# Moving the ternary weight preparation behind the first attention, with its loads on another queue and its scaling on another engine

## The diff under test

The preparation of w1 and w2 moves, with its order unchanged, from before the loop over the sequences to the place between attention and FFN of the first one. Its chunks get a buffer `wtile` of their own and are loaded on GpSimd's queue, and the scaling of a chunk goes from VectorE to ScalarE. To make room, the buffers `scjunk`, `M_s`, `Rowo` and `sxm` go: their users take `scr_a` or `scr_b`, and the maxima of the FFN are transposed straight from the float32 `scr_d`, with a float32 identity.

```diff
-    scjunk = sb("scjunk", [P, D], F32)
-    M_s = sb("M_s", [P, 512], BF16)
-    Rowo = sb("Rowo", [P, 512], F32)
+    wtile = sb("wtile", [P, 2 * D], F32)
-    sxm = sb("sxm_s", [8, P], F32)
...
-    def ln_stats(src_ap, src_res, psum_src=False, extra_reads=()):
+    def ln_stats(src_ap, src_res, psum_src=False, extra_reads=(),
+                 junk=None, junk_res="scr_b"):
...
     def w_mean_pass(wh, ncols, col0):
...
-            xres = "xt%d" % (ich % 2)
-            xsl = xtile[:, (ich % 2) * D:(ich % 2) * D + D]
-            em.dma(SY, xsl, wh[:, ich * D:(ich + 1) * D], writes=(xres,))
+            xres = "wt%d" % (ich % 2)
+            xsl = wtile[:, (ich % 2) * D:(ich % 2) * D + D]
+            em.dma(GP, xsl, wh[:, ich * D:(ich + 1) * D], writes=(xres,))
...
     def tern_chunk(wh, ich, sw_col):
-        xres = "xt%d" % (ich % 2)
-        xsl = xtile[:, (ich % 2) * D:(ich % 2) * D + D]
-        em.dma(SY, xsl, wh[:, ich * D:(ich + 1) * D], writes=(xres,))
-        em.op(DV, lambda e, x=xsl, c=sw_col: e.tensor_scalar(
-            scr_a[:, :], x, st[:, c:c + 1], None, ALU.mult),
-            reads=(xres, "st"), writes=("scr_a",))
+        xres = "wt%d" % (ich % 2)
+        xsl = wtile[:, (ich % 2) * D:(ich % 2) * D + D]
+        em.dma(GP, xsl, wh[:, ich * D:(ich + 1) * D], writes=(xres,))
+        em.op(SC, lambda e, x=xsl, c=sw_col: e.activation(
+            scr_c[:, :], x, ACT.Copy, bias=0.0, scale=st[:, c:c + 1]),
+            reads=(xres, "st", "consts"), writes=("scr_c",))
         em.op(DV, lambda e: e.tensor_single_scalar(
-            scr_b[:, :], scr_a[:, :], 0.5, ALU.is_ge),
-            reads=("scr_a",), writes=("scr_b",))
+            scr_d[:, :], scr_c[:, :], 0.5, ALU.is_ge),
+            reads=("scr_c",), writes=("scr_d",))
         em.op(DV, lambda e: e.scalar_tensor_tensor(
-            tbf[:, :], scr_a[:, :], -0.5, scr_b[:, :],
+            tbf[:, :], scr_c[:, :], -0.5, scr_d[:, :],
             ALU.is_lt, ALU.subtract),
...
     for sq in range(NSEQ):
         em.region = "attn"
...
+        if sq == 0:
+            w_mean_pass(w1_h, CC * D, 16)
...
         em.region = "ffn"
         for i in range(NT):
             xsl = x2[:, i * D:(i + 1) * D]
-            ln_stats(xsl, "x2")
+            ln_stats(xsl, "x2", junk=scr_a, junk_res="scr_a")
...
-            em.op(DV, lambda e: e.tensor_copy(M_s[:, 0:BLK], scr_d[:, 0:BLK]),
-                  reads=("scr_d",), writes=("M",))
             for q4 in range(BT):
-                src = M_s[:, q4 * P:(q4 + 1) * P]
+                src = scr_d[:, q4 * P:(q4 + 1) * P]
...
-                    p, s, idb[:, :], start=True, stop=True),
-                    reads=("M", "consts"), writes=(pres,))
+                    p, s, idf[:, :], start=True, stop=True),
+                    reads=("scr_d", "consts"), writes=(pres,))
...
-                    sxm[0:BT, :], sxT[0:BT, :],
+                    scr_b[0:BT, 0:P], sxT[0:BT, :],
...
-                ln_stats(scr_d[:, :], "scr_d")
+                ln_stats(scr_d[:, :], "scr_d", junk=scr_a, junk_res="scr_a")
```

More of the change, by code:

```diff
@@ L279, in pe_transpose @@
             reads=(pres, "consts") + tuple(scres), writes=tuple(writes))
-    def ln_stats(src_ap, src_res, psum_src=False, extra_reads=()):
+    def ln_stats(src_ap, src_res, psum_src=False, extra_reads=(),
+                 junk=None, junk_res="scr_b"):
         rr = (src_res,) + tuple(extra_reads)
         rc_ = rr + ("consts",)
+        jk = scr_b if junk is None else junk
         if psum_src:
@@ L286, in ln_stats @@
                   reads=rr, writes=("st",))
[L287 to L294, removed]
-        else:
-            em.op(SC, lambda e, x=src_ap: e.activation(
-                scjunk[:, :], x, ACT.Copy, bias=0.0, scale=1.0,
+            em.op(SC, lambda e, x=src_ap, j=jk: e.activation(
+                j[:, 0:512], x[:, 0:512], ACT.Square, bias=0.0,
+                scale=1.0), reads=rc_, writes=(junk_res,))
+            em.op(SC, lambda e, x=src_ap, j=jk: e.activation(
+                j[:, 512:1024], x[:, 512:1024], ACT.Square, bias=0.0,
+                scale=1.0), reads=rc_, writes=(junk_res,))
+            em.op(DV, lambda e, j=jk: e.reduce_sum(st[:, 1:2], j[:, :], AX),
+                  reads=(junk_res,), writes=("st",))
+        else:
+            em.op(SC, lambda e, x=src_ap, j=jk: e.activation(
+                j[:, :], x, ACT.Copy, bias=0.0, scale=1.0,
                 accum_out=st[:, 0:1]),
-                reads=rc_, writes=("scjunk", "st"))
-            em.op(SC, lambda e, x=src_ap: e.activation(
-                scjunk[:, :], x, ACT.Square, bias=0.0, scale=1.0,
+                reads=rc_, writes=(junk_res, "st"))
+            em.op(SC, lambda e, x=src_ap, j=jk: e.activation(
+                j[:, :], x, ACT.Square, bias=0.0, scale=1.0,
                 accum_out=st[:, 1:2]),
-                reads=rc_, writes=("scjunk", "st"))
+                reads=rc_, writes=(junk_res, "st"))
         em.op(DV, lambda e: e.tensor_scalar(st[:, 2:3], st[:, 0:1], 1.0 / D,
@@ L405, in tern_chunk @@
             ALU.is_lt, ALU.subtract),
[L406 to L436, removed]
+            reads=("scr_c", "scr_d"), writes=("tbf",))
@@ L565, in build_nc @@
                     reads=("scr_a", xres), writes=("x2",))
+        if sq == 0:
+            w_mean_pass(w1_h, CC * D, 16)
+            w_scale_finish(16, 896, 22, 23)
+            em.op(DV, lambda e: e.tensor_scalar(
+                cwt[:, :], cwt[:, :], st[:, 23:24], None, ALU.mult),
+                reads=("cwt", "st"), writes=("cwt",))
+            for cc in range(CC):
+                tern_chunk(w1_h, cc, 22)
+                for dc in range(HC):
+                    src = tbf[:, dc * P:(dc + 1) * P]
+                    dst = qTw[:, dc * 512 + (cc % 4) * P: dc * 512 + (cc % 4 + 1) * P]
+                    pe_transpose(src, dst,
+                                 reads=("tbf",), writes=("qTw",))
+                if cc % 4 == 3:
+                    em.dma(SY, scr_ap(w1_s, cc // 4, HC * 512), qTw[:, 0:HC * 512],
+                           reads=("qTw",))
+            w_mean_pass(w2_h, HC * DH, 32)
+            w_scale_finish(32, 900, 40, 41)
+            for dc in range(HC):
+                for g in range(DH // D):
+                    tern_chunk(w2_h, dc * 4 + g, 40)
+                    for k in range(8):
+                        cc = g * 8 + k
+                        src = tbf[:, k * P:(k + 1) * P]
+                        dst = qTw[:, cc * P:(cc + 1) * P]
+                        pe_transpose(src, dst,
+                                     reads=("tbf",), writes=("qTw",))
+                em.dma(SY, scr_ap(w2_s, dc, CC * P), qTw[:, 0:CC * P],
+                       reads=("qTw",))
         em.region = "ffn"
@@ L727, in build_nc @@
                 em.op(DV, lambda e, r=q4: e.tensor_scalar(
-                    sxm[0:BT, :], sxT[0:BT, :],
+                    scr_b[0:BT, 0:P], sxT[0:BT, :],
                     idf[0:BT, r:r + 1], None, ALU.mult),
-                    reads=("sxT", "consts"), writes=("sxm",))
+                    reads=("sxT", "consts"), writes=("scr_b",))
                 em.op(TE, lambda e, p=ps_r: e.matmul(
-                    p, on8[0:BT, :], sxm[0:BT, :],
+                    p, on8[0:BT, :], scr_b[0:BT, 0:P],
                     start=True, stop=True),
-                    reads=("sxm", "consts"), writes=("pSB",))
+                    reads=("scr_b", "consts"), writes=("pSB",))
                 em.op(SC, lambda e, p=ps_r, q=q4:
```

## The computation

```python
def attn(x):                       # x is layernormed first
    q = x @ Wq.T + bq; k = x @ Wk.T + bk; v = x @ Wv.T
    scores = (q @ k.T) * D         # D[i,j] = 0.96875**(i-j) for i >= j, else 0
    return scores @ v

def act_quant(x):
    scale = 127.0 / clip(max(abs(x), axis=-1), 1e-5)
    return clip(round(x * scale), -128, 127) / scale
def weight_quant(w):
    scale = 1.0 / clip(mean(abs(w)), 1e-5)
    return clip(round(w * scale), -1, 1) / scale

def ffn(x):                        # x is layernormed first
    h = act_quant(x) @ weight_quant(w1).T
    h = silu(depthwise_conv1d(h, conv_w, conv_b))     # 3 taps over time
    return act_quant(h) @ weight_quant(w2).T

x = x + layernorm(attn(layernorm(x)))
x = x + layernorm(ffn(layernorm(x)))
```

## The kernel as it stood

| | |
|---|---|
| time, median of 2 runs | 8932.77 us (8927.38 to 8938.17) |
| profiled execution, its own time | 8926.67 us |
| its span on the slowest core | 8925.1 us |
| TensorE matmul busy | 4465.1 us (50%) |
| VectorE busy | 2337.4 us (26%) |
| ScalarE busy | 1459.7 us (16%) |
| GpSimd busy | 1.9 us (0%) |
| chain that ended last | PE 47%, DVE 17%, issue 17%, DMA 11%, ACT 7% |
| granted TensorE clock | 1.00 up to 1050 us, 0.50 to 0.55 after 1100 us |

### Profiler output for the unedited kernel

The page is one execution under the profiler, slowest core; times in us unless marked ns, Lnnn a source line. Parts: engine busy times, 40 slices in busy tenths (PEclk is TensorE's granted clock), DMA queues, the critical chain, the costliest instruction groups (busy, mean ns, idle before and its releaser), DMA issues.

```text
span 8925.1 us, 51056 instructions; the slowest of 8 cores (8907.0 to 8925.1 us)
## 1 busy us (share of the span) xinstructions
PE 4465.1 (50%) x10456; PEld 1092.5 (12%) x10456; DVE 2337.4 (26%) x3675; ACT 1459.7 (16%) x3353; POOL 1.9 (0%) x7
## 2 busy tenths in 40 slices
PE   2213566561536635636635665671546546536635
PEld 0001111110111101101101111110111111101101
DVE  1442110114250250250240101114341250250250
ACT  2213101113210201201201001103210310210201
POOL 0000000000000000000000000000000000000000
PEclk9999855555555555555555555555555555555555
DMA  3442101100001001001001101000001001001001
GB/s 79 134 146 95 47 31 40 45 12 0 24 19 38 29 19 40 31 19 38 29 19 52 36 36 46 33 24 0 19 19 38 33 14 39 32 19 38 30 17 38
DMA packets 61774, 334.85 MB, mean 38 GB/s; under 512 B 7737, under 2 KB 7874, under 8 KB 39618
## 3 DMA queue, kind: packets, MB, share of 16 engines
q1 hardware_dynamic: 56466, 308.52, 9.8%
q10 hardware_dynamic: 4608, 16.78, 0.5%
q0 software_dynamic: 432, 6.29, 0.4%
HBM read 298.01 MB, written 39.85 MB: 38 GB/s over the span
## 4 chain that ended last, share of the span: by engine, by line
PE 47%; DVE 17%; issue 17%; DMA 11%; ACT 7%; DVEq 1%; ACTq 0%; SPq 0%; POOLq 0%
PE pA L635 8%; PE pB L635 8%; DMA wring<-w_s 6%; PE pO L771 3%; PE pS L771 3%; PE pP L771 3%; PE pA L473 3%; PE pB L473 3%; DMA xtile<-w 2%; PE pS L274 2%; PE pO L553 2%; DVE scr_b L751 2%; DVE hq L755 2%; PE pA L520 2%; DVE scr_a L742 2%
## 5 line engine op out<-in xcount | busy, mean ns | idle before, releaser
L635 PE MATMUL pA<-kT,wring 128*128 128x257 bf16 (+1 forms) x2048 | 777.8, 380 | 559.5 <-DMA wring<-w_s 290.6
L635 PE MATMUL pB<-kT,wring 128*128 128x257 bf16 (+1 forms) x2048 | 777.3, 380 | 267.3
L274 PE MATMUL pS<-idb_s,tbf 128*128 128x128 bf16 x1024 | 267.0, 266 | 1069.2 <-DVE tbf L604 441.8
L660 DVE SCALAR_TENSOR_TENSOR scr_b<-hstr,cw_s,scr_a 128x512 f32<-128x512 f32 x256 | 192.4, 751 | 1663.9 <-ACT scr_a L656 1646.7
L304 DVE TENSOR_SCALAR st<-st 128x1 f32<-128x1 f32 x128 | 19.7, 154 | 2205.6 <-ACT scjunk L300 2202.2
L771 PE MATMUL pA<-hq,wring 128*128 128x512 bf16 x256 | 149.8, 585 | 698.8 <-DVE hq L755 698.8
L771 PE MATMUL pS<-hq,wring 128*128 128x512 bf16 x512 | 299.0, 584 | 156.0 <-DMA wring<-w_s 81.9
L771 PE MATMUL pO<-hq,wring 128*128 128x512 bf16 x512 | 299.1, 584 | 154.9 <-DMA wring<-w_s 80.8
L771 PE MATMUL pP<-hq,wring 128*128 128x512 bf16 x512 | 299.0, 584 | 154.8 <-DMA wring<-w_s 80.7
L778 ACT ACTIVATE hq<-pA 128x512 bf16<-128x512 f32 x8 | 4.8, 598 | 2254.2 <-PE pS L771 2254.2
L473 PE MATMUL pA<-xlT,wring 128*128 128x512 bf16 x512 | 301.3, 588 | 136.2 <-DMA wring<-aw_s 64.8
(11 more groups left out here) (134 smaller groups left out, 4369.1 us busy)
## 6 DMA issues: line engine op xcount, KB each, us to landing
wring<-w_s SPq DMA_DIRECT2D x128, 1024.0 KB, 4.9
xtile<-w SPq DMA_DIRECT2D x128, 512.0 KB, 3.9
wring<-aw_s SPq DMA_DIRECT2D x24, 2048.0 KB, 8.1
xtile<-x SPq DMA_DIRECT2D x64, 512.0 KB, 3.7
w_s<-qTw SPq DMA_DIRECT2D x16, 1024.0 KB, 4.8
y<-scr_b ACTq DMA_DIRECT2D x32, 512.0 KB, 2.7
aw_s<-tbf SPq DMA_DIRECT2D x24, 256.0 KB, 2.0
wring<-wq POOLq DMA_DIRECT2D x1, 2048.0 KB, 16.7
```

Of the source, the lines that this page charges most:

```text
L274: em.op(TE, lambda e, s=src_ap, p=ps_ap, i=ident: e.matmul(p, s, i[:, :], start=True, stop=True), reads=tuple(reads) + ("consts",), writes ...
L635: e.matmul(o, l, r, start=(h == 0), stop=(h == HC - 1)),
L660: em.op(DV, lambda e, h=hs, c=c1c: e.scalar_tensor_tensor(scr_b[:, 0:BLK], h[:, 1:BLK + 1], c, scr_a[:, 0:BLK], ALU.mult, ALU.add), reads= ...
```

## A guess before measuring

No engine was taken as full where the change acts: chains of small waits bound weight preparation and FFN block ends. 43 + 45 + 38 = +126 us, a little taken off for overlap, gave 9,045 us, range 8,930 to 9,135.

## Timing with the edit

Run time stayed within half a per cent, up by 0.44%.

The changed kernel took 8975.54 us (median of 9 runs, 8963.62 to 8981.94), the kernel before 8937.46 us (median of 8): a ratio of 1.0044, 95% interval 1.0033 to 1.0055. It is slower, by about 38 us (0.4%).

What follows compares the result with a forecast made beforehand.

Steps and rivals of the forecast that it cites:

- Ternarizing, forecast +43 us: Weight preparation: the gap after the store goes, but scaling, compare and ternary write in series make a chunk 7.4 us; +43 us.
- the wait for the store: Ternarizing: a short wait for the store on top of four 7.4 us chunks, so that four take 31 us.
- Mean passes, forecast +45 us: Weight preparation's mean passes: slower loads on GpSimd's queue add 0.7 us for each of 64 chunks; +45 us.
- the 5.3 us for a load on GpSimd's queue: Mean passes: 512 KB estimated at 5.3 us, from 16.7 us for 2048 KB on that queue; SyncE's load took 3.9 us.
- Block ends, forecast +38 us: Ends of FFN blocks: float32 transposes of the maxima cost 45 us, less 7 us for the removed copy; +38 us.
- the count: Ends of FFN blocks: 64 transposes of the maxima were counted, all on the path to the second product.
- the unit price: Ends of FFN blocks: each transpose of the maxima takes about 0.7 us more in float32 than in bfloat16, weight loads included.
- The move to behind the attention and the shared junk buffers, forecast zero: Preparation's new place: only its first two loads can run under attention, so the move brings nothing; shared junk buffers cost nothing.
- The way to the other side: Ternarizing: scaling hides between evictions, chunks keep 4.9 us and gaps vanish, saving 140 us; with loads no slower, 8,830 us.
- The granted clock: Whole kernel: the clock may move, but attention's products ran at about the same rate at 1.0 and 0.5; given nothing.

## Review

### Why the prediction was right in its direction and wrong in its size

**The main cause.** The change joins two moves of opposite sign. The scaling of a ternary chunk on ScalarE, behind the eight evictions of the chunk before, costs 115 to 118 us; the weight loads on a queue of their own, no longer behind the stores, give back 72 to 75 us. Everything else in the change (the new place, the shared junk buffers, the float32 transposes) adds up to nothing that can be measured: without the two moves the ratio to before is 0.9997 (0.9988 to 1.0007). Timed, with queue and engine put back singly and together:

| weight loads on | scaling on VectorE | scaling on ScalarE |
|---|---|---|
| SyncE's queue | 8932.58 us | 9050.87 us |
| GpSimd's queue | 8860.21 us | 8975.54 us (the change) |

Across a row the engine costs 118.3 and 115.3 us, down a column the queue saves 72.4 and 75.3 us; the 3 us between them are within the scatter of the runs, so the two moves barely act on each other. Against the kernel before (8936.07 us), 115.3 - 72.4 - 3.5 = +39.4 us. And it is the place in ScalarE's order that costs, not the engine's speed: with the loads on GpSimd's queue and the scaling still on ScalarE, but issued one chunk ahead, in front of the evictions, the kernel took 8869.52 us, 106 us less than the change and 9 us more than with the scaling on VectorE.

The traces of the slowest cores say the same of the stage. Ternarizing is from the start of the first scaling of a weight's 32 chunks to the end of the last, the mean pass from its first reduction to the first scaling, both summed over w1 and w2:

| kernel | ternarizing, us | mean passes, us |
|---|---|---|
| before | 422.6 | 174.6 |
| SyncE's queue, VectorE | 418.3 | 167.7 |
| SyncE's queue, ScalarE | 546.9 | 172.7 |
| GpSimd's queue, VectorE | 336.3 | 186.7 |
| GpSimd's queue, ScalarE (the change) | 457.1 | 190.4 |
| GpSimd's queue, ScalarE one chunk ahead | 359.4 | 187.9 |

In ternarizing the scaling on ScalarE costs 128.6 us and 120.8 us, somewhat more than the 118 and 115 us timed. GpSimd's queue saves 82.0 us there (418.3 to 336.3, with the scaling on VectorE) and gives 19.0 us of it back in the mean passes.

**Ternarizing, forecast +43 us: the mechanism was right, the size half of it.** The forecast was that the load leaves the gap after the store, but that scaling, compare and ternary write then stand in series after the evictions, so that TensorE's pause grows from 1.7 to about 4.2 us and a chunk takes 7.4 us; with a short wait for the store, four chunks take 31 us in place of 28.3. The pause came out at 4.09 us and four chunks at 29.7 us, which is 4 x 7.4. So the step that was mis-sized is the wait for the store, 1.4 us in every four chunks: it all but vanished, since the store had nearly landed when TensorE's first transposes came. The first eviction began 0.5 us after them (1553.55 to 1554.06), where it is 0.4 to 0.7 us in the chunks without a store. 16 x (29.7 - 28.3) is 22 us, and the trace has the same: +34.5 us between the first and the last scaling of each weight (422.6 to 457.1), less 12.0 us at the turn from w1 to w2, which the forecast's 16 groups of four chunks include. There the time from w1's last scaling to w2's first reduction fell from 14.2 us (495.32 to 509.47) to 2.2 us (1690.46 to 1692.64), as w2's first load was no longer issued behind w1's last store but 13 us ahead of it. The scaling of 128x1024 took 1138 ns where about 1.2 us was estimated. The Trainium skill, "ScalarE: Activation LUTs", section "What ACT_TABLE_LOAD costs", gives 186 ns plus 0.833 ns a column, and some 93 ns for an operand that is a column; an estimate by that is 1132 ns, and the trace agrees.

**Mean passes, forecast +45 us: the step that failed was the 5.3 us for a load on GpSimd's queue.** It was drawn from one load of 2048 KB that took 16.7 us, but that load reads twice as many bytes as it writes and converts them to bfloat16 on the way; no run shows which of this makes it slow. A plain load of 512 KB landed after 3.6 us, as on SyncE's queue (3.6 to 3.7 us in the new place). With the scaling on VectorE in both, GpSimd's queue made the two mean passes 19.0 us longer (167.7 to 186.7), 0.3 us a chunk and not 0.7; over all cores and kernels they took 165 to 176 us with the loads on SyncE's queue and 186 to 190 us on GpSimd's. Against the kernel before, the change made them 15.8 us longer (174.6 to 190.4). The reductions of the changed kernel waited for loads as follows (count, shortest/median/longest ns; then us of waiting and times):

```profile
L357 DVE TENSOR_REDUCE st<-wtile x48: 1219/1220/1221, 1392.3 to 1783.0; 128x1 f32<-128x1024 f32 x48
its engine sat idle before it (us, times) until:
  DMA wtile<-w: 62.7, 48
```

and those of the kernel with queue and engine put back, on SyncE's queue:

```profile
L357 DVE TENSOR_REDUCE st<-wtile x48: 1219/1220/1221, 1385.9 to 1751.0; 128x1 f32<-128x1024 f32 x48
its engine sat idle before it (us, times) until:
  DMA wtile<-w: 48.3, 48
```

The 14.4 us between them over 48 reductions are the same 0.3 us. Most of it stands between the reduction that frees a buffer and the issue of the next load into it. On GpSimd's queue:

```profile
1400.55 1.22 DVE L357 TENSOR_REDUCE st<-wtile 128x1 f32<-128x1024 f32 x1 [1.10 <-DMA wtile<-w]
...
1402.32 0.53 POOL L129 DMA_DIRECT2D wtile<-w  x1 [2.06 <-DVE st L360]
```

and on SyncE's, with queue and engine put back:

```profile
1400.09 1.22 DVE L357 TENSOR_REDUCE st<-wtile 128x1 f32<-128x1024 f32 x1 [0.91 <-DMA wtile<-w]
1401.40 5.11 SPq L129 DMA_DIRECT2D wtile<-w  x3
```

GpSimd's issue begins 0.55 us after the end of the reduction (1401.77 to 1402.32), SyncE's 0.09 us (1401.31 to 1401.40). A buffer is loaded every second chunk, so that is 0.23 of the 0.3 us a chunk. The Trainium skill, "DMA: Bandwidth & Descriptors", section "Anatomy of one DMA — SWDGE (gpsimd) path", gives about 2.0 us plus bytes over 436e3; an estimate by that is 3.2 us for 512 KB, and the trace, with 3.6 us, is near it.

**Block ends, forecast +38 us, measured about +5: two steps failed, the count and the unit price.** The forecast took 16 FFN blocks, and there are 8: two sequences of four; the copy that was removed stood eight times in the trace. So there are 32 transposes of the maxima, not 64. And it took 0.7 us more for each of them. The timeline at the end of a block, before:

```profile
2553.96 0.69 DVE L683 TENSOR_TENSOR scr_d<-scr_d,scr_c 128x512 f32<-128x512 f32 x1
2554.76 0.43 DVE L687 CAST M_s<-scr_d 128x512 bf16<-128x512 f32 x1
...
2555.33 0.37 PE L695 MATMUL pS<-idb_s,M_s 128*128 128x128 bf16 x2 [12.54 <-DVE M_s L687]
...
2557.52 0.17 DVE L701 TENSOR_SCALAR st<-st 128x4 f32<-128x4 f32 x1
```

and after:

```profile
2598.33 0.69 DVE L682 TENSOR_TENSOR scr_d<-scr_d,scr_c 128x512 f32<-128x512 f32 x1
...
2599.17 1.19 PE L692 MATMUL pS<-idf_s,scr_d 128*128 128x128 f32 x4 [12.00 <-DVE scr_d L682]
...
2600.59 1.26 PE L692 MATMUL pS<-idf_s,scr_d 128*128 128x128 f32 x4 [0.23 <-PE pS L692]
...
2602.42 0.17 DVE L698 TENSOR_SCALAR st<-st 128x4 f32<-128x4 f32 x1
```

From the end of the last maximum to the instruction after the reductions it is 2.87 us before (2554.65 to 2557.52) and 3.40 us after (2599.02 to 2602.42): +0.53 us a block, so +4 us in all. Over all blocks and cores it is 0.56 us, and the stretch from the first quantized tile to the end grew by 5.5 us at the median core. Two transposes in float32 take 1.19 us for four instructions, whose weight loads overlap; in bfloat16 the copy stood ahead of them and the transposes already waited for the reductions. The kernel with queue and engine put back, which keeps the float32 transposes, was no slower than before, 8932.58 against 8936.07 us, so they can't have cost 38 us.

**The move to behind the attention and the shared junk buffers, forecast zero: right in total.** The kernel with queue and engine put back shows it, with a ratio to before of 0.9997 (0.9988 to 1.0007).

**The way to the other side.** The prediction named it: if the scaling hid between the evictions, the gaps would vanish at an unchanged 4.9 us a chunk, and the time would be 8,830 us. With the scaling hidden it is 8860 us on VectorE and 8870 us on ScalarE one chunk ahead; that figure had 38 us for the block ends in it, of which some 5 were there, but left out the store's landing, which with the scaling on VectorE still delays one chunk in four by 2.4 us (38 us over 16), and the mean passes, 12 us longer than before. With the scaling on VectorE that leaves some 13 us unplaced.

**The sum.** Forecast were 43 + 45 + 38 = 126 us, cut to 112; by the traces it was 22.5 + 15.8 + 4 = 42 us; timed were 38. All three terms had the right sign, but were about two, three and eight times too large.

### What to carry to other kernels

When work moves to another engine, look first at what stands ahead of it in that engine's program order: 1.1 us of scaling cost 1.8 us a chunk (115 us over 64) because it came after eight evictions, and some 9 us in all when it was issued in front of them. A queue that carries loads and stores holds a load back until the store's own wait is over; giving the loads another queue is worth what the chain waits there, here 72 to 75 us, and should be tried by itself. When a change bundles such moves, take them back singly and together, since a small total can hide a gain: here a loss of 38 us hid one of 72 to 75.

### What the runs showed of the hardware that was not expected

The queue is held by a wait, not by the transfer. With the loads back on SyncE's queue a load issued right behind a store landed 5.6 us later, but before its issue it had stood for the whole of the evictions that the store waited for. The Trainium skill says it in "DMA: Bandwidth & Descriptors", section "Anatomy of one DMA — SWDGE (gpsimd) path": a semaphore wait happens on the issuing sequencer, ahead of dispatch, and the trace agrees, since the load is issued 0.4 us after the store (1540.91 and 1541.33). The Trainium skill, "Trainium Kernel Development and Optimization", section "Key Constraints", says that issuing from several engines at once saves only the sequencer's issue time; here a store's issue took 0.33 us, and the other queue was worth 72 us, so the measurement says more: it also takes the load out from behind that wait.

The granted clock did not show in the time. In both kernels it fell from 1.00 (2.4 GHz) to near 0.5 (1.2 GHz) in the course of the first attention's products: it stood at 1.00 up to about 1050 us before and up to about 446 us after, and the mean over the span went from 0.568 to 0.533 on core 3. The first attention, which had the higher level at its start in both, took 1160 us before (from its first load's issue at 820.73 to 1980.81) and 1164 us after (204.42 to 1368.72). The weight preparation ran at 1.00 before and at 0.50 in its new place, and its transposes took 266 and 265 ns; with queue and engine put back it took 600.6 us at 0.50, against 611.4 at 1.00. In the kernel before, attention's products of 512 columns took 590 ns at either level.
